# A state-space layer with a quantised linear layer: single-call Silu and softplus, merged exponentials, sums by accumulating turns, B spread by turns, and another order of head, loop and tail

### What is the reference?

```python
xn = layernorm(x)                                   # x: (4, 1024, 256)
# state-space part, D = 256 channels, STATE = 16, CONV = 4 taps
xc = silu(causal_depthwise_conv(xn, conv_w) + conv_b)
delta = softplus(xc @ Wd.T + bd)
Bm, Cm = xc @ Wb.T, xc @ Wc.T                       # (b, l, 16)
A = -exp(log_a)                                     # (256, 16)
# for every token, channel d and state n:
#   h = exp(A * delta) * h + delta * xc * Bm        # recurrence over tokens
#   y = sum_n h * Cm
gate = sigmoid(xn @ Wg.T + bg)
ssm = (y * gate) @ Wo.T + bo
# linear part
scale = max(abs(kernel)) / 7
w = clip(round(kernel / scale), -8, 7) * scale
ffn = xn @ w + bias + (xn @ a) @ b
return x + ssm + ffn
```

### Which lines change?

Silu and softplus become one activation each, with a small activation ahead of them that brings their table. The decays of both parts of a state lie side by side and come from one exponential of 1,024 tokens; five slots hold them. B of the prefix is now projected by tokens, as B and C of the main part were, and is spread over partitions by four turns of a broadcast column for each state, in place of one matmul of three bf16 parts; the flag of the prefix is multiplied into it. The sums over states are turns that accumulate. Three of the four convolutions are done on VectorE. x comes in four transfers at the head of two queues, in a layout by partitions, and the output leaves in that layout too. GpSimd and ScalarE share the normalising and u * B by tiles; GpSimd also clips. Its quantising steps 10 to 16 stand behind states 3 to 9. The order of TensorE in head, loop and tail is new, and the last state's scaling by C is on ScalarE. Lines that are taken out stand in the kernel above; shown here are the lines put in, cut to the core.

```diff
...
+    WARM_UPS = 20
+    SLOTS = 5
...
+    out = dram("out", [P, TT, D], "ExternalOutput")
...
+        def tiles_of_act(n):
+            return 0 if n <= 2 else 2 if n >= STATE - 3 else 1
...
+            sp.dma_start(x_tok[:, PREFIX, first], x_in[PREFIX][:, first]).then_inc(x_loaded[PREFIX][0], 16)
+            sp.dma_start(x_tok[:, MAIN, first], x_in[MAIN][:, first]).then_inc(x_loaded[MAIN][0], 16)
             sp.dma_start(ident[:], ident_in).then_inc(ident_loaded, 16)
...
+                elif step == 14:
+                    pool.wait_ge(quant_steps, 14)
+                    nc.gpsimd.tensor_scalar(q_val[:], q_val[:], -QMAX - 1.0, QMAX, ALU.max, ALU.min
+                                            ).then_inc(quant_steps, 1)
...
+            def times_u_halves(n):
+                pool.wait_ge(exps_ready, HALVES * n + HALVES)
+                eu = slot(n)[:, :, PREFIX]
+                nc.gpsimd.tensor_tensor(eu, eu, u[:, PREFIX], ALU.mult).then_inc(eu_ready, HALVES)
...
+                for tt in range(TT - tiles_of_act(n)):
...
+            pool.wait_ge(cols_loaded, 16)
+            pool.wait_ge(ident_loaded, 16)
...
+            normalise(PREFIX)
+            normalise(MAIN)
...
+            scales()
+            for step in range(9):
                 quantise(step)
             for h in range(HALVES):
...
+                pool.wait_ge(delta_ready, h + 1)
+                nc.gpsimd.tensor_tensor(u[:, PREFIX, h], delta_p[:, h], xc[:, PREFIX, h],
                                         ALU.mult).then_inc(u_ready[PREFIX], 1)
...
+            quantise(9)
+            pool.wait_ge(u_ready[PREFIX], HALVES)
+            pool.wait_ge(bc_ready, 1)
+            pool.wait_ge(u_tok_ready, PAIRS)
+            times_b(1)
+            for h in range(HALVES):
+                times_u(1, h)
+            for n in range(2, STATE):
                 times_b(n)
...
+                times_u_halves(n)
+                if n in (3, 4, 5, 6, 7, 8, 9):
+                    quantise(7 + n)
...
+            def silu(c, h):
+                if (c, h) == (PREFIX, 0):
+                    act.wait_ge(conv_done, 1)
+                    conv = conv_ps
                 else:
...
+                    at = {(PREFIX, 1): 0, (MAIN, 1): 1, (MAIN, 0): 2}[c, h]
+                    act.wait_ge(conv_done_dve, at + 1)
+                    conv = acc[:, at]
+                nc.scalar.activation(xc[:, c, h], conv, ACT.Silu, bias=col(CONV_B, h)).then_inc(xc_ready, 1)
+            def softplus(c, h):
                 act.wait_ge(delta_done, HALVES * c + h + 1)
...
+                to = delta_p[:, h] if c == PREFIX else steps[:, h, MAIN]
+                nc.scalar.activation(to, delta_ps(c, h), ACT.Softplus, bias=col(BD, h)).then_inc(delta_ready, 1)
+            def exponentials(n, h):
                 act.wait_ge(steps_ready, h + 1)
...
+                act.wait_ge(delta_ready, HALVES + h + 1)
+                if n >= SLOTS:
+                    act.wait_ge(scanned, HALVES * (n - SLOTS) + h + 1)
+                nc.scalar.activation(slot(n)[:, h], steps[:, h], ACT.Exp,
+                                     scale=a_col[:, h, n:n + 1]).then_inc(exps_ready, 1)
...
+                for tt in range(TT - tiles_of_act(n), TT):
+                    ins = nc.scalar.activation(ub_tok_slot(n)[:, tt], u_tok[:, tt], ACT.Identity,
+                                               scale=bc_tok[:, tt, n:n + 1])
+                ins.then_inc(ub_act, 1)
+            act.wait_ge(cols_loaded, 16)
+            nc.scalar.activation(a_col[:], cols[:, :, LOG_A:LOG_A + STATE], ACT.Exp).then_inc(a_exp, 1)
+            act.wait_ge(zeros_set, 1)
+            nc.scalar.activation(tables[:, 0:1], steps[:, 0, PREFIX, 0:1], ACT.Silu)
+            normalise(PREFIX)
+            copy_turned(PREFIX, 1, 2)
+            normalise(MAIN)
+            copy_turned(MAIN, 1, 3)
+            silu(PREFIX, 1)
+            copy_turned(MAIN, 0, 4)
             act.wait_ge(ab_done, 1)
             nc.scalar.copy(ab_sb[:], ab_ps).then_inc(ab_copied, 1)
...
+            silu(PREFIX, 0)
+            silu(MAIN, 1)
+            silu(MAIN, 0)
+            nc.scalar.activation(tables[:, 1:2], steps[:, 0, PREFIX, 0:1], ACT.Softplus)
+            for c in (PREFIX, MAIN):
+                for h in range(HALVES):
+                    softplus(c, h)
+            nc.scalar.activation(tables[:, 2:3], steps[:, 0, PREFIX, 0:1], ACT.Exp)
             act.wait_ge(a_ready, 1)
...
+            for n in range(2):
+                for h in range(HALVES):
+                    exponentials(n, h)
+            act.wait_ge(bg_halved, 1)
             for h in range(HALVES):
                 act.wait_ge(gate_done, h + 1)
...
+                nc.scalar.activation(gate_t[:, h], gate_ps(h), ACT.Tanh, scale=0.5,
+                                     bias=col(BG, h)).then_inc(gate_ready, 1)
             for h in range(HALVES):
...
+                exponentials(2, h)
             for n in range(STATE):
                 if n > 0:
                     times_c(n - 1, 0)
                     times_c(n - 1, 1)
...
+                if n + 3 < STATE:
+                    for h in range(HALVES):
+                        exponentials(n + 3, h)
+                if n == 0:
+                    times_b_last(2)
+                if n + 3 < STATE:
+                    times_b_last(n + 3)
+            for j in range(PAIRS):
+                times_c(LAST, j)
...
+            def start_state(n, h):
+                dve.wait_ge(b_filled, n + 1)
+                if n == 0:
+                    dve.wait_ge(eu_first, h + 1)
                 else:
...
+                    dve.wait_ge(eu_ready, HALVES * (n - 1) + h + 1)
+                eu = slot(n)[:, h, PREFIX]
+                nc.vector.scalar_tensor_tensor(out=eu, in0=eu, scalar=1.0, in1=b_ps, op0=ALU.mult, op1=ALU.mult,
+                                               accum_out=h0[:, n, h:h + 1]).then_inc(h0_ready, 1)
...
+            dve.wait_ge(copied_act, 1)
+            dve.wait_ge(zeros_set, 1)
+            convolve(0, PREFIX, 1)
...
+            dve.wait_ge(pads_ready, 1)
+            dve.wait_ge(copied_act, 2)
+            convolve(1, MAIN, 1)
+            dve.wait_ge(copied_act, 3)
+            convolve(2, MAIN, 0)
+            sum_steps(0)
+            main_u(0)
+            sum_steps(1)
+            main_u(1)
+            dve.wait_ge(flag_loaded, 16)
+            dve.wait_ge(bp_done, 1)
+            nc.vector.tensor_scalar(bp_tok[:], bp_ps, prefix_counts[:], None, ALU.mult).then_inc(bp_ready, 1)
...
+            for j in range(PAIRS):
+                dve.wait_ge(u_turned, 1)
+                nc.vector.tensor_copy(u_tok[:, 2 * j:2 * j + 2].rearrange("p t d -> p (t d)"), banks[:, 4 + j]
+                                      ).then_inc(u_tok_ready, 1)
+            for h in range(HALVES):
+                first_times_u(h)
+                start_state(0, h)
+            for h in range(HALVES):
+                first_times_b(h)
             scan(0)
             for n in range(1, STATE):
...
+                for h in range(HALVES):
+                    start_state(n, h)
                 scan(n)
...
+            def spread(to, tok, n):
+                for tt in range(TT):
+                    ins = nc.tensor.transpose(to[:, tt * P:(tt + 1) * P],
+                                              tok[:, tt, n:n + 1].broadcast_to([P, P]), ident[:])
+                return ins
             def fill_b(n):
                 if n >= 1:
                     pe.wait_ge(h0_ready, HALVES * n)
...
+                spread(b_ps, bp_tok, n).then_inc(b_filled, 1)
...
+                                               is_transpose=True,
...
+            transposes(PREFIX, range(HALVES))
...
+            pe.wait_ge(zeros_set, 1)
+            convolve(0)
+            transposes(MAIN, (1, 0))
+            convolve(1)
...
+            convolve(2)
+            convolve(3)
             pe.wait_ge(wd_loaded, 16)
...
+            pe.wait_ge(max_all, 1)
+            pe.wait_ge(xc_ready, HALVES)
+            for e in range(HALVES):
+                project_delta(PREFIX, e)
+            pe.wait_ge(xc_ready, 2 * HALVES)
+            pe.wait_ge(copied_act, 1)
+            for e in range(HALVES):
+                project_delta(MAIN, e)
             pe.wait_ge(wbc_loaded, 16)
...
+            pe.wait_ge(delta_ready, 2)
+            project_prefix_b()
             project_bc()
...
+            pe.wait_ge(ab_copied, 1)
+            for h in range(HALVES):
+                turn_u(h)
+            pe.wait_ge(bp_ready, 1)
+            pe.wait_ge(delta_ready, 3)
             fill_b(0)
...
+            pe.wait_ge(bc_ready, 1)
+            pe.wait_ge(copied_act, 3)
+            spread(b_first_ps, bc_tok, 0).then_inc(b_first_done, 1)
             pe.wait_ge(wg_loaded, 16)
...
             project_gate(0)
             project_gate(1)
+            pe.wait_ge(ub_first, HALVES)
             turn_ub(1, 0)
+            fill_b(1)
             for n in range(STATE):
```

(96 more changed lines are left out.)

688 lines of the change are left out of this document (191 added, 497 removed).

### What did one profiled run look like?

How to read it: one execution, slowest core, us unless ns; L and a number is a source line. 1 busy time by engine, 2 the same in 40 slices (tenths; PEclk the granted TensorE clock), 3 DMA queues, 4 the chain that set the end, 5 groups by cost and what they waited for, 6 DMA issues and landing times.

```text
span 131.5 us, 2609 instructions; the slowest of 8 cores (125.9 to 131.5 us)
## 1 busy us (share of the span) xinstructions
PE 113.4 (86%) x655; PEld 82.8 (63%) x655; DVE 96.1 (73%) x171; ACT 92.1 (70%) x179; POOL 86.3 (66%) x109
## 2 busy tenths in 40 slices
PE   4985779999974499299997999999999999979991
PEld 1323334443540355179886888998889888969980
DVE  0255868625999990929499999999889888985542
ACT  0040395199998069994999999999999998944000
POOL 2043357993696835999998999898888989400000
PEclk9999997799986869955999999999999999999999
DMA  1987300000000000000000000000000000000004
GB/s 40 253 206 174 103 0 2 0 2 5 2 0 0 0 0 0 0 0 0 5 0 2 2 0 5 0 0 0 5 2 0 2 5 0 0 0 5 0 0 160
DMA packets 3805, 3.23 MB, mean 25 GB/s; under 512 B 960, under 2 KB 3648, under 8 KB 3792
## 3 DMA queue, kind: packets, MB, share of 16 engines
q1 hardware_dynamic: 2912, 2.52, 7.3%
q10 hardware_dynamic: 880, 0.55, 1.9%
HBM read 2.55 MB, written 0.52 MB: 23 GB/s over the span
## 4 chain that ended last, share of the span: by engine, by line
PE 43%; ACT 18%; issue 12%; DVE 10%; DMA 8%; POOL 4%; ACTq 1%; SPq 1%; DVEq 0%; POOLq 0%
PE banks L950 16%; DMA x_tok<-x 8%; PE banks L936 6%; ACT hc_tok L525 5%; PE banks L851 4%; PE banks L904 4%; ACT main_decays L516 4%; PE banks L1020 3%; ACT exps L508 3%; PE banks L917 3%; PE banks L878 3%; DVE b_parts L790 2%; DVE hist L725 2%; POOL exps L410 2%; PE banks L885 2%
## 5 line engine op out<-in xcount | busy, mean ns | idle before, releaser
L410 POOL TENSOR_TENSOR exps<-exps,u 128x1024 f32<-128x1024 f32 (+1 forms) x17 | 38.5, 2265 | 6.4 <-ACT exps L508 5.9
L725 DVE TENSOR_TENSOR_SCAN hist<-main_decays,h,banks 128x512 f32<-128x512 f32 (+1 forms) x32 | 38.1, 1230 | 0.0
L950 PE MATMUL banks<-ident_sb,hc_tok 128*128 128x128 f32 x240 | 32.2, 290 | 1.9 <-ACT hc_tok L525 1.9
L950 PEld LDWEIGHTS banks<-ident_sb,hc_tok 128*128 128x128 f32 x240 | 29.6, 201 | 5.6 <-issue 5.5
L698 DVE SCALAR_TENSOR_TENSOR exps<-exps,prefix_counts_sb,banks 128x512 f32<-128x512 f32 x32 | 22.6, 744 | 11.6 <-PE banks L885 11.5
L525 ACT ACTIVATE hc_tok<-banks,bc_tok 128x256 f32<-128x256 f32 x60 | 24.0, 514 | 4.7 <-PE banks L936 4.7
L516 ACT ACTIVATE main_decays<-steps,a_col 128x512 f32<-128x512 f32 x32 | 24.1, 767 | 0.0
L508 ACT ACTIVATE exps<-steps,a_col 128x512 f32<-128x512 f32 x32 | 24.0, 755 | 0.0
L421 POOL TENSOR_SCALAR ub_tok<-u_tok,bc_tok 128x256 f32<-128x256 f32 x45 | 20.9, 484 | 2.9 <-ACT u_tok L573 2.9
L904 PE MATMUL banks<-ident_sb,ub_tok 128*128 128x128 f32 x120 | 16.6, 283 | 3.6 <-POOL ub_tok L421 2.6
L904 PEld LDWEIGHTS banks<-ident_sb,ub_tok 128*128 128x128 f32 x120 | 14.3, 147 | 4.5 <-issue 4.5
(11 more groups left out here) (118 smaller groups left out, 137.0 us busy)
## 6 DMA issues: line engine op xcount, KB each, us to landing
x_tok<-x SPq DMA_DIRECT2D x1, 512.0 KB, 10.5
x_tok<-x SPq DMA_DIRECT2D x1, 256.0 KB, 4.7
x_tok<-x ACTq DMA_DIRECT2D x1, 256.0 KB, 5.5
kern_sb<-kern ACTq DMA_DIRECT2D x1, 256.0 KB, 10.3
WdT<-wd_t SPq DMA_DIRECT2D x1, 256.0 KB, 10.6
bias_sb<-bias SPq DMA_DIRECT2D x1, 256.0 KB, 8.8
WgT<-wg_t SPq DMA_DIRECT2D x1, 256.0 KB, 8.8
WoT<-wo_t SPq DMA_DIRECT2D x1, 256.0 KB, 8.6
```

Of the source, the lines that this page charges most:

```text
L410: nc.gpsimd.tensor_tensor(eu, eu, u[:, PREFIX, halves], ALU.mult).then_inc(eu_ready, halves.stop - halves.start)
L725: nc.vector.tensor_tensor_scan(hist_slot(n)[:, h, tok], decays_slot(n)[:, h, tok], ub_ps(i)[:, tok], start, ALU.mult, ALU.add).then_inc(sc ...
L950: ins = nc.tensor.matmul(y_ps(j)[:, h, t * P:(t + 1) * P], hc_tok[:, n % 2, 2 * j + t, h * P:(h + 1) * P], ident[:], start=(n == 0 and h = ...
```

### How fast was the old version?

| | us |
|---|---|
| time, median of 3 runs (132.6 to 134.6) | 132.74 |
| span of the profiled execution, slowest core (the cores: 125.9 to 131.5) | 131.5 |
| the profiled execution's TensorE busy, weight loads | 113.4 (86%), 82.8 |
| VectorE, ScalarE, GpSimd busy | 96.1 (73%), 92.1 (70%), 86.3 (66%) |
| VectorE: the scans from a start state, 30 of 512 tokens and 2 of 256 (L725); sums for the start states (L698) | 38.1, mean 1.23; 22.6, mean 0.74 |
| first scan starts, last (of 4 half scans for the last state) starts | 46.7, 119.1 |
| main part of x, 512 KB on one queue, from issue to landing | 10.5 |
| one table load of ScalarE | 1.28 |

### What happened to the run time?

New time over old: 0.9585, so faster.

| | before | changed |
|---|---|---|
| time, median, us | 134.02 (132.6 to 134.6, 5 runs) | 127.94 (127.75 to 130.79, 5 runs) |
| span of the profiled execution | 131.5 | 126.4 |
| GpSimd busy | 86.3 (66%) | 95.6 (76%) |
| TensorE, VectorE, ScalarE busy | 113.4, 96.1, 92.1 | 97.1, 87.4, 80.6 |

The ratio is 0.9585, interval 0.9504 to 0.9666: faster by 4.1%. Measured again the ratio was 0.9647 (0.9543 to 0.9752), with 127.95 us against 133.14. The forecast of 117.5 us asked for more than twice the gain.

A forecast was written before the change was run, and what follows sets the result against it. The loop was taken as a ring of engines, limited near 4.1 us a state by GpSimd and VectorE. Gains of 8, 4, 2 and 1 us: 131.5 - 15 = 116.5 of span, plus 1.2 is 117.7; predicted 117.5 us, 113 to 124.

The forecast's parts named there:

- the loop begins 8 us sooner: Head: dropping the split of B, casts and softplus wait, and earlier input, less table loads, starts the loop some 8 us sooner.
- 2 to 3 us of the input's loading: Head: input on both queues first should save 2 to 3 us of 10.5.
- the steady loop: Steady states: TensorE gets slack, GpSimd and VectorE take over the limit near 4.1 us a state.
- the first states: First states of the loop: about 4 us gained through earlier work and fewer passes.
- The later states: Steady states of the loop, 4.30 us each before: about 2 us gained in all.
- the end (-0.5 us, 1 forecast): End of the kernel: 1 us gained.
- The rival: Loop: turns with gaps leave TensorE at the lower clock, over 6 us a state, kernel about 145 us; slower had chance 0.05.

### Why was the prediction wrong?

**Outcome and main cause.** The kernel became 4.1% faster, 134.02 to 127.94 us; 117.5 us was forecast, from a loop that would start 8 us sooner, gain 4 us in its first states and 2 in the steady ones, and an end shorter by 1 us. The gain is in the loop over the states, and the forecast gain of the head is missing: the first scan began at 48.73 us and not at 46.69. The main cause is GpSimd, to which the change gave more work and whose queue the forecast did not follow in order of time: from 24.5 to 97.0 us the chain of waits lies on it, and from 40 us on it hardly pauses. Left out of the kernel, its quantising steps were worth about 8 us: 119.3 and 120.3 us in the two of four executions in which no core fell behind at a lower clock, against 127.95. Two causes add to it in the head: the low TensorE clock, worth 3.0 us (124.94 us with nothing but 50 warm-ups for 20), and the late columns, worth 1.9 us more (123.06 us with both mended). The steps and these two were not taken away together, so how far they add up is open. Of the instructions that were exchanged, the accumulating turns are worth 3.5 us (131.45 us with plain matmuls back) and the merged exponentials 2.0 us (129.91).

**The step that failed: the loop begins 8 us sooner.** The forecast took away what it could see go, the splitting of B in three parts, which ended in a 2.83 us subtraction, the three-step softplus and 2 to 3 us of the input's loading. All of that did go: the last softplus ended at 35.8 us, where its last step had ended at 39.3. But the head was then paced by things that the change had put in or moved, and that the forecast did not price in order of time:

- GpSimd's queue began with the taps, and these waited for the columns until 10.2 us. The normalising behind them waited too, with its statistics ready at 6.7 us.
- GpSimd normalises a tile of 256 in 1.22 us; VectorE had needed 0.41 to 0.49.
- TensorE had no work from 8.05 to 14.52 us. Its granted clock was 0.60 from 10 to 22 us, where it had been 0.86 to 1.00. With the gap filled by warm-ups it was 1.00, the maximum's turn came at 20.41 and not 23.52 us, the first scan at 45.64 and not 48.73, and the end 3.1 us sooner. The shift went through the whole kernel unchanged, which shows that the head is on the path.
- The quantising steps of GpSimd start with that maximum. They began at 31.2 us where they had begun at 21.2, and so they stood in front of the product of delta and xc: delta of the prefix was there at 33.7 us, the product began at 42.1 and had begun at 33.7 before. VectorE waited for it. With the steps left out the first scan came 3.6 us sooner (medians over the cores 44.4 and 48.0 us). Before the change they were done at 30.8 us, ahead of what the product needs.
- VectorE, now with three convolutions, held GpSimd up. Each tap reads two inputs from SBUF, and operations of GpSimd on one element took 0.66 to 0.76 us while they ran, 0.27 when the first input came from PSUM. The Trainium skill ("SBUF — State Buffer", "Who interferes with whom") states that a VectorE instruction with two SBUF inputs contends with a GpSimd instruction that reads SBUF. By that rule the operations should be short again once one input comes from PSUM; the trace agrees (the chain of scale operations fell from 6.6 to 4.1 us). The time fell by 0.8 us, and by 1.4 in the two of four executions in which no core had a lower clock than the others; more did not come, since GpSimd's later products then met VectorE's prefix sums, which also read SBUF.

**The second miss: who limits the steady loop.** It was forecast that TensorE would get slack and that GpSimd and VectorE would take over near 4.1 us a state. GpSimd was right, the price of its added steps was not: seven quantising steps, the clip among them, are 7.2 us of work or 1.0 us a state on top of 3.7 for a product and its tiles. States 4 to 10 took 4.78 us each, against 4.06 in the kernel before. The clip took 1.95 us, nearly three times one of the plain scalings (0.69), and its state took 5.9 us. TensorE waited 2.6 us in that state and its clock fell to the lower level, but GpSimd's products stood 5.87 us apart there by its own work, so the clock is not what made it long. Without the steps the same states took 5.2 us less on the six cores with the higher mean clock (23.4 to 23.5 for 28.7), which is the 5.2 us of work left out between them.

**What was sized too low: the first states.** About 4 us were forecast, 8.6 came (24.45 to 15.81 us for states 0 to 4). Neither the sums nor the exponentials make it: with either put back these states took 15.8 us again. The trace of the kernel before shows where its time went. GpSimd waited 2.9 us for the copies of u by tokens, which came behind the subtraction for B at 46.9 us and are made at 40.1 us now, and 1.6 us more for exponentials. Then TensorE was at its lower clock from 57 to 62 us, and the sums of one state took 3.7 us there:

```profile
58.40 3.71 PE banks L950 x16
```

In the changed kernel GpSimd waits for nothing in these states. That it is the earlier work of ScalarE and TensorE that made the gain is read from the traces; no run took it back. The gate's projection, 4.5 us on TensorE, moved ahead of the first scan too (46.6 to 41.5 us). Before, it held the turns for state 1 up by 1.3 us at most: their input was ready at 49.6 us, and they began at 50.95.

**What held.** The later states (-2.3 us) and the end (-0.5 us, 1 forecast) went the way that was forecast. The shorter sums alone are worth 1.4 us in states 10 to 15 and 2.0 in the end; what took 1.5 us of the end back was not looked for. The rival, a TensorE at the lower clock through the whole loop for lack of work, did not happen: with TensorE busy for 66% of the time between 60 and 80 us, with nothing but turns, the granted clock was 1.00. It did fall in places, to 0.59 between 50 and 54 us and to 0.50 between 82 and 84, where GpSimd set the pace and it cost nothing that shows.

### What carries over to other kernels?

When a change takes long steps out of a head, list for each engine what its queue holds there, in order and with the landing of each input: the path jumps to the queue that was idle before, here GpSimd's. Its first entry waited for a small transfer placed third, and side work that had been done before its turn came now stood in front of a product that others waited for. Keep TensorE busy until its first real work can start, and do so again after every reordering, since the number of warm-ups was set for another order; but warm-ups that last longer than the wait delay the work itself. An exchange of instructions gains nothing where another engine sets the pace: the shorter sums paid only in the last states and the tail, and side work that "fits between" on the pacing engine costs its full length.

### What did the runs show of the hardware?

- TensorE's clock in the head followed how long it had been idle ahead of its first turn. With the columns first, three cores were idle for 0.8 to 0.9 us, kept the full clock and spanned 119.0 to 119.8 us; five were idle for 2.2 to 4.0 us, dropped to a mean of 0.57 to 0.72 from 10 to 22 us and spanned 121.9 to 125.0. One of these five had its first turn at the same 9.6 us as the three.
- Turns alone kept the full clock: 1.00 between 60 and 80 us, with TensorE busy for 66%.
- A GpSimd `tensor_scalar` with two scalars from SBUF took 1.22 us for 256 elements a partition; with one from SBUF and an immediate it took 0.49 for 256 and 0.69 for 512.
- A clip by maximum and minimum of 512 elements took 1.95 us on GpSimd and had taken 1.79 us on VectorE.
- One exponential of 1,024 tokens kept ScalarE busy for 1.11 us, two of 512 for 1.30, with the overlap of calls counted once; an f32 turn group of eight takes 0.87 us, the same through a plain f32 matmul 1.98 us in twice as many instructions.
